# Scores in row halves, probabilities scaled before their transposes, and written-out orders for the first and last batches of a cross-attention

### Which function is being tuned?

```python
def attention(x, latents, mask):                # x: context, latents: layernorm(x of the block)
    x, latents = layer_norm(x, ...), layer_norm(latents, ...)
    q = latents @ Wq                                        # 112 x 512
    k, v = split(concatenate([x, latents], 1) @ Wkv, 2)     # 487 x 512 each
    q, k = l2norm(q) * q_scale, l2norm(k) * k_scale         # per head
    sim = where(full_mask, einsum('bhid,bhjd->bhij', q, k) * 8, -max)
    out = einsum('bhij,bhjd->bhid', softmax(sim), v)
    return layer_norm(out @ Wo, ...)

x = x + tanh(g_xattn) * attention(ctx, layernorm(x), mask)
x = x + tanh(g_ffn) * experts(layernorm(x))
```

### What does the change do?

1. A score product takes a half of the rows: the high parts of both heads of a pair lie in one tile (64 partitions each), the low parts in another, and each head gets three products of 64 rows, given out in turn to the upper and the lower row half. Keys and queries are split by one instruction over 128 partitions instead of two over 64; the copy of the queries to the other side goes.
2. The reciprocals are taken for two heads at a time, and ScalarE scales each head's probabilities before they are transposed. The spreading product, its copy and the multiplication of the output go. The masked scores and the probabilities share one buffer of four heads, the transposed probabilities have eight buffers instead of four, and four heads are attended to at a time instead of two.
3. The first four slots and the last four have written-out orders on every engine; the loop's order is another one too. `Wkv` is loaded and split in two halves; the five key and query products of the first batch go to five different banks; 32 warming products stand ahead of the first keys. The splitting of the first expert's weights goes to the end of the attention's work on VectorE.

```diff
-    def scores(slot, h):
+    def scores(slot, pair):
...
-        wait_for(pe, neg_done, H * b + h - 1)
-        side = h % 2
-        nc.tensor.matmul(bankS[0:S, h % 2, 0:KP], qT[:, par, side, h // 2, :], kT[:, par, side, h // 2, :],
-                         start=True, stop=False)
-        nc.tensor.matmul(bankS[0:S, h % 2, 0:KP], qT_low[:, par, side, h // 2, :], kT[:, par, side, h // 2, :],
-                         start=False, stop=True).then_inc(s_full, 1)
+        wait_for(pe, neg_done, H * b + 2 * pair)
+        for n, (a, k) in enumerate(((0, 0), (1, 0), (0, 1))):
+            for side, rows in enumerate(SIDES):
+                last = nc.tensor.matmul(bankS[0:S, side, 0:KP], qT[rows, par, a, pair, :], kT[rows, par, k, pair, :],
+                                        start=(n == 0), stop=(n == 2), tile_position=(side * DH, 0))
+        last.then_inc(s_full, 2)
...
     def empty_k(slot, t):
-        for side, rows in enumerate(SIDES):
-            last = nc.scalar.activation(kT[rows, par, side, :, t * KR:(t + 1) * KR],
-                                        pieces(KI, KR)(bankT[t_bank_of(f"kT{t}")])[rows], ACT.Copy)
-        last.then_inc(t_high, 1)
+        nc.scalar.activation(kT[:, par, 0, :, t * KR:(t + 1) * KR],
+                             pieces(KI, KR)(bankT[t_bank_of(f"kT{t}")]), ACT.Copy).then_inc(t_high, 1)
...
     def low_k(slot, t):
-        for side, rows in enumerate(SIDES):
-            last = nc.vector.tensor_tensor(kT[SIDES[1 - side], par, side, :, cols], pieces(KI, KR)(bankT[bank])[rows],
-                                           kT[rows, par, side, :, cols].bitcast(F32), ALU.subtract)
-        last.then_inc(t_free[bank], 1)
+        nc.vector.tensor_tensor(kT[:, par, 1, :, cols], pieces(KI, KR)(bankT[bank]),
+                                kT[:, par, 0, :, cols].bitcast(F32), ALU.subtract).then_inc(t_free[bank], 1)
...
+    def scale_p(slot, k, h):
+        b, _, _ = slot.at(k)
+        wait_for(act, rden_done, H // 2 * b + h // 2 + 1)
+        nc.scalar.activation(prob[:, h % 4, :], prob[:, h % 4, :], ACT.Copy, scale=rden[:, h:h + 1]).then_inc(scaled, 1)
...
-    def normalise(slot):
-        nc.vector.tensor_tensor(on[:, :, :], pieces(KI, S)(bankO), rden_rows[:, :, :], ALU.mult).then_inc(on_done, 1)
...
-    def spread_rden(slot):
-        for h in range(H):
-            last = nc.tensor.matmul(bank[rows, c * S:(c + 1) * S], rden[:, h:h + 1].to_broadcast([S, DH]),
-                                    ident[0:S, 0:S], start=True, stop=True, tile_position=(0, (h % 2) * DH))
...
+    def k_bank(slot, m):
+        if not slot.steady and slot.s == -1:
+            return (bankK, bankS[:, 0, :], bankS[:, 1, :], bankP, bankO)[m]
+        return bankK
...
-    sp.dma_start(wkv_raw, Wkv.rearrange("(k p) n -> p k n", p=P)).then_inc(wkv_in, 16)
+    for half in range(2):
+        sp.dma_start(wkv_raw[:, :, half * INNER:(half + 1) * INNER],
+                     Wkv.rearrange("(k p) n -> p k n", p=P)[:, :, half * INNER:(half + 1) * INNER]).then_inc(wkv_in[half], 16)
...
+    def start(a, b, c, d):          # TensorE; every engine has its own start, do and finish
+        warm(26)
+        transpose_x(a, 0)
+        transpose_x(a, 1)
+        warm(6)
+        keys(b, 0)
+        values(b, 0)
+        keys(b, 1)
...
+    def finish(a, b, c, d):         # VectorE, its last lines
...
+        out_rows(c)
+        gate_stats(d)
+        gate_norm(d)
+        low_w2_first()
+        low_w1_first()
```

More of the change, by code:

```diff
@@ L102, in t_before @@
         if slot.steady or 2 <= slot.s <= B - 2:
-            return start + (slot.s - 2) * (len(T_ORDER) // 2)
+            return start + (slot.s - 2) * sum(1 for n in T_ORDER if t_bank_of(n) == bank)
         if slot.s < 2:
@@ L865, in _, with start @@
-            run_slots(act, do)
+            def start(a, b, c, d):
+                high_kv(0)
+                high_x(a, 0)
+                high_x(a, 1)
+                high_kv(1)
+                square_k(b, 0)
+                copy_k(b, 0)
+                high_wq()
+                square_k(b, 1)
+                empty_v(b, 0)
+                copy_k(b, 1)
+                square_k(b, 2)
+                empty_k(b, 0)
+                square_k(b, 3)
+                copy_k(b, 2)
+                empty_v(b, 1)
+                square_k(b, 4)
+                copy_k(b, 3)
+                empty_k(b, 1)
+                copy_k(b, 4)
+                empty_k(b, 2)
+                empty_v(b, 2)
+                high_wo()
+                empty_k(b, 3)
+                empty_q(b)
+                high_x(b, 0)
+                high_x(b, 1)
+                empty_v(b, 3)
+                exp(c, 0)
+                square_k(c, 0)
+                copy_k(c, 0)
+                exp(c, 1)
+                exp(c, 2)
+                scale_p(c, 0, 0)
+                square_k(c, 1)
+                copy_k(c, 1)
+                scale_p(c, 0, 1)
+                empty_v(c, 0)
+                empty_p(c, 0, 0)
+                exp(c, 3)
+                square_k(c, 2)
+                copy_k(c, 2)
+                empty_k(c, 0)
+                scale_p(c, 0, 2)
+                scale_p(c, 0, 3)
+                empty_p(c, 0, 1)
+                square_k(c, 3)
+                copy_k(c, 3)
+                exp(c, 4)
+                exp(c, 5)
+                empty_v(c, 1)
+                square_k(c, 4)
+                empty_k(c, 1)
+                empty_p(c, 0, 2)
+                copy_k(c, 4)
+                empty_k(c, 2)
+                empty_v(c, 2)
+                scale_p(c, 0, 4)
+                empty_k(c, 3)
+                empty_p(c, 0, 3)
+                exp(c, 6)
+                empty_q(c)
+                scale_p(c, 0, 5)
+                exp(c, 7)
+                high_x(c, 0)
+                high_x(c, 1)
+                empty_p(c, 0, 4)
+                scale_p(d, -1, 6)
+                scale_p(d, -1, 7)
+                empty_p(c, 0, 5)
+                exp(d, 0)
+                square_k(d, 0)
+                copy_k(d, 0)
+                exp(d, 1)
+                empty_p(d, -1, 6)
+                empty_v(c, 3)
+                square_k(d, 1)
+                copy_k(d, 1)
+                empty_p(d, -1, 7)
+                exp(d, 2)
+                exp(d, 3)
+                square_k(d, 2)
+                copy_k(d, 2)
+                scale_p(d, 0, 0)
+                scale_p(d, 0, 1)
+                empty_v(d, 0)
+                high_o(d)
+                scale_p(d, 0, 2)
+                empty_k(d, 0)
+                empty_p(d, 0, 0)
+                scale_p(d, 0, 3)
+                square_k(d, 3)
+                copy_k(d, 3)
+                exp(d, 4)
+                empty_v(d, 1)
+                empty_p(d, 0, 1)
+                empty_k(d, 1)
+                square_k(d, 4)
+                empty_k(d, 2)
+                empty_p(d, 0, 2)
+                exp(d, 5)
+                empty_v(d, 2)
+                copy_k(d, 4)
+                scale_p(d, 0, 4)
+                empty_p(d, 0, 3)
+                empty_k(d, 3)
+                empty_p(d, 0, 4)
+                empty_q(d)
+                scale_p(d, 0, 5)
+                exp(d, 6)
+                high_x(d, 0)
+                high_x(d, 1)
+                exp(d, 7)
+                empty_p(d, 0, 5)
+                empty_v(d, 3)
@@ L868, in _ @@
+            run_slots(act, start, do, finish)
             for bank in range(2):
@@ L1235, in _, with scale_latent_rows, start @@
-            run_slots(dve, do)
+            def scale_latent_rows():
+                dve.wait_ge(rows_in, 16 * 4)
+                link(nc.vector.tensor_scalar(lat_w[:, 0, :], lat_w[:, 0, :], TWICE_GAIN, None, ALU.mult))
+            def start(a, b, c, d):
+                norm_begin(a)
+                scale_latent_rows()
+                norm_rows(a)
+                norm_end(a)
+                low_kv(0)
+                low_x(a, 0)
+                low_x(a, 1)
+                low_kv(1)
+                norm_begin(b)
+                sum_squares(b, 0)
+                norm_rows(b)
+                sum_squares(b, 1)
+                unit(b, 0)
+                scale_qk()
+                low_wq()
+                sum_squares(b, 2)
+                low_k(b, 0)
+                norm_end(b)
+                unit(b, 1)
+                sum_squares(b, 3)
+                unit(b, 2)
+                sum_squares(b, 4)
+                low_k(b, 1)
+                mask_row(b)
+                unit(b, 3)
+                low_k(b, 2)
+                unit(b, 4)
+                low_k(b, 3)
+                low_q(b)
+                low_x(b, 0)
+                low_x(b, 1)
+                negated(c, 0)
+                negated(c, 1)
+                norm_begin(c)
+                negated(c, 2)
+                sum_squares(c, 0)
+                divide(c, 0, 0)
+                norm_rows(c)
+                negated(c, 3)
+                sum_squares(c, 1)
```

(272 more changed lines are left out.)

798 lines of the change are left out of this document (393 added, 405 removed).

### What does the profiler show before the change?

The page is one execution under the profiler, slowest core; times in us unless marked ns, Lnnn a source line. Parts: engine busy times, 40 slices in busy tenths (PEclk is TensorE's granted clock), DMA queues, the critical chain, the costliest instruction groups (busy, mean ns, idle before and its releaser), DMA issues.

```text
span 766.5 us, 16665 instructions
## 1 busy us (share of the span) xinstructions
PE 680.5 (89%) x5079; PEld 583.8 (76%) x5079; DVE 639.3 (83%) x1625; ACT 497.2 (65%) x1003; POOL 346.0 (45%) x382
## 2 busy tenths in 40 slices
PE   0689999999999999999999999951199999999993
PEld 0467888888888888888888888741089999999992
DVE  7679999989999999999999997747759888888761
ACT  1468889888898888898898898941014433334420
POOL 1325355546546546556446545311022565444533
PEclk9979999999999999999999999995569999999997
DMA  7301022101101101101100000005001565544422
GB/s 200 98 0 34 28 83 73 46 14 32 44 12 32 44 12 32 44 12 32 39 12 11 18 2 18 19 14 170 0 26 50 134 159 147 147 120 115 104 25 24
DMA packets 29591, 42.61 MB, mean 56 GB/s; under 512 B 3456, under 2 KB 23744, under 8 KB 29440
## 3 DMA queue, kind: packets, MB, share of 16 engines
q1 hardware_dynamic: 23920, 34.78, 14.8%
q0 software_dynamic: 5632, 7.34, 5.9%
HBM read 34.78 MB, written 7.34 MB: 55 GB/s over the span
## 4 chain that ended last, share of the span: by engine, by line
PE 82%; DVE 7%; issue 3%; SPq 2%; ACT 2%; DMA 1%; POOL 1%; DVEq 0%; POOLq 0%; ACTq 0%
PE bankK L407 20%; PE bankV L407 19%; PE bankS L407 10%; PE bankO L1552 7%; PE bankP L1537 7%; PE bankS L1528 4%; PE bankS L1530 3%; PE bankT L1504 3%; DVE hit L1263 2%; PE bankT L1563 2%; PE bankT L1462 1%; DMA b_rows<-in_L_ffn_b_dram 1%; PE bankO L1700 1%; PE bankT L1513 1%; PE bankT L1594 1%
## 5 line engine op out<-in xcount | busy, mean ns | idle before, releaser
L517 POOL TENSOR_TENSOR rnorm<-ss_max,minus_half 122x8 f32<-122x8 f32 (+1 forms) x80 | 135.8, 1697 | 6.7
L407 PE MATMUL bankK<-even 128*122 128x512 f32 x384 | 103.6, 406 | 8.2 <-DVE even L1094 5.8
L407 PE MATMUL bankV<-even 128*122 128x512 f32 x384 | 106.5, 413 | 0.1
L734 ACT ACTIVATE prob<-negs,least 112x488 f32<-112x488 f32 x128 | 89.7, 703 | 25.4 <-DVE least L1026 24.9
L892 ACT ACTIVATE hid<-bankS,b1T 128x448 f32<-128x448 f32 x64 | 40.7, 635 | 97.7 <-PE bankS L407 97.7
L1026 DVE CUSTOM_DVE_ANT_0 negs<-bankS,nm 112x488 f32<-112x488 f32 x128 | 84.1, 658 | 14.3 <-PE bankS L1530 9.2
L407 PEld LDWEIGHTS bankK<-even 128*122 128x122 f32 x384 | 70.2, 187 | 28.8 <-DVE even L1094 6.2
L588 POOL DMA_INDIRECT ex<-tokens_scratch,idx x32 | 42.4, 1324 | 107.0 <-issue 79.0
L1106 DVE TENSOR_TENSOR kT<-bankT,kT 64x488 fp32r<-64x488 f32 x128 | 85.0, 664 | 3.9 <-ACT kT L704 0.7
L407 PEld LDWEIGHTS bankV<-even 128*122 128x122 f32 x384 | 68.8, 189 | 15.4 <-DVE y_o L1055 0.3
L741 ACT ACTIVATE pT<-bankP 122x448 f32<-122x448 f32 x128 | 69.7, 544 | 10.4 <-PE bankP L1537 9.1
(11 more groups left out here) (224 smaller groups left out, 1522.6 us busy)
## 6 DMA issues: line engine op xcount, KB each, us to landing
raw<-in_L_ffn_W_dram SPq DMA_DIRECT2D x16, 1024.0 KB, 5.7
ctx_in<-in_ctx_dram SPq DMA_DIRECT2D x16, 375.0 KB
x_in<-in_x_dram SPq DMA_DIRECT2D x16, 112.0 KB
x_res<-in_x_dram SPq DMA_DIRECT2D x16, 112.0 KB, 2.2
out_dram<-x SPq DMA_DIRECT2D x16, 112.0 KB, 1.9
tokens_scratch<-x SPq DMA_DIRECT2D x16, 112.0 KB, 1.9
raw<-in_L_xattn_Wkv_dram SPq DMA_DIRECT2D x1, 1024.0 KB, 10.7
b_all<-in_L_ffn_b_dram SPq DMA_DIRECT2D x1, 896.0 KB, 5.2
```

The source lines that it names most:

```text
L407: mm = nc.tensor.matmul(out, lhs(a), rhs(b), start=first and n == 0, stop=last and n == 2)
L517: nc.gpsimd.tensor_tensor(rnorm[0:rows, m, :], ss_max[0:rows, m, :], minus_half[0:rows, 0:H], ALU.pow).then_inc(rn_done, 1)
L734: nc.scalar.activation(prob[:, h % 2, :], negs[:, h % 2, :], ACT.Exp, bias=least[:, h:h + 1], scale=-1.0, accum_out=den[:, par, h:h + 1]). ...
```

### How long did it take before?

| | us |
|---|---|
| time, median of 3 runs | 767.14 |
| lowest and highest of them | 766.91 and 768.47 |
| the profiled execution, its own time | 768.66 |
| span of the profiled execution | 766.5 |
| TensorE busy in that span | 680.5 (89%) |
| VectorE busy | 639.3 (83%) |
| ScalarE busy | 497.2 (65%) |
| GpSimd busy | 346.0 (45%) |

### What did the forecast say?

The prediction took TensorE to bound the attention loop. From 767 us it took 20 us for some 14 batches, 5 at the start and 4 net at the end: 738 us, between 723 and 756.

### Faster or slower?

Change in run time: -4.3%.

| | before | after |
|---|---|---|
| time, median (us) | 767.81 (4 runs) | 735.20 (4 runs, 732.68 to 736.76) |
| ratio to before, 95% interval | | 0.957 (0.955 to 0.960) |
| the profiled execution, its own time and span | 768.66, 766.5 | 735.01, 733.2 |
| TensorE busy | 680.5 (89%) | 668.1 (91%) |
| VectorE busy | 639.3 (83%) | 578.3 (79%) |

The change wins 4.3%, 32.6 us. Where it comes from is read at landmarks that both traces have: TensorE's first key product, the query products of a batch, which it runs once in every slot, and its first instruction of the search.

The account below looks back on a forecast made before the run.

Parts of the forecast that it names:

- The loop bound by TensorE: Attention loop: TensorE is busy all of 200 to 300 us at full clock, VectorE at 94%, ScalarE at 87%.
- waits on ScalarE would give back a part: Loop: ScalarE at 94% of the new pace keeps a batch at 27.2 us, where TensorE would need 26.7 us.
- ScalarE's work did stay at 25 us a batch: Loop: ScalarE loses four copies of 0.57 us, gains eight scalings of about that length; its 25 us stay.
- The spreading product, 0.9 us a batch: Loop, TensorE: the spreading product goes, 6.6 us in seven batches or 0.9 us each.
- Another 1.0 us a batch from score products in row halves that run at the same time: Loop, TensorE: a pair's six products take three steps of about 0.25 us instead of about 1.0 us, saving 1.0 us a batch.
- 20 us, 1.4 us each: Attention: a batch goes from 28.6 to 27.2 us, 1.4 us less, for some 14 batches: 20 us.
- 5 us at the start: Start, TensorE idle for 6.7 of 20 us from 20 us on: half weights, five banks and warming win about 5 us.
- 4 us net at the end: End, TensorE busy for 9.6 of 20 us: written-out order may win 6 us, late splitting costs 2, 4 us net.
- The 2 us to be lost to the late splitting of the experts' weights: End: the late splitting of expert weights on VectorE costs 2 us.
- The rival, row halves that run one behind the other (773 us): Loop: a pair needs 1.5 us, 14 batches lose 15 us, ends win 9: about 773 us; slower by over 0.2% 0.11.

### Why the prediction came out right, with terms that were not

The kernel went from 767.8 to 735.2 us, where 738 us had been forecast; but the sum was right because two errors cancelled, and that they did is luck. Of the 33.3 us between the two traces the start won 12.9 us up to the first batch's query products, forecast at 5; the fourteen batches behind them won 13.6 us, forecast at 20; and what follows won the rest, forecast at 4. So the gain has two main causes of about equal size: first products that no longer wait (for a load that they do not need, and for one bank), and a batch that TensorE, which sets the pace, does in 28.26 us instead of 29.20, by the sum of the rows mainly because the spreading product is gone (0.87 us).

**The loop bound by TensorE: right.** It is busy for 100 of 100 us in the loop before and after. (The forecast put a batch before at 28.6 us, 200 us over seven; it took 29.20 us, which is an error of the pace and not of the savings taken off it.) With eight scalings on ScalarE cut to one column, ScalarE fell from 89% to 79% and a batch stayed at 28.26 us. So the forecast that waits on ScalarE would give back a part was wrong. ScalarE's work did stay at 25 us a batch as forecast, but by other terms: a scaling takes 0.70 us, not about 0.57, and the copies of the keys, which the forecast kept, halve (32.0 to 17.2 us in 200 us, 2.1 us a batch). VectorE's relief (94% to 84%) can by the same bound win nothing in the loop; that was not tried.

**The spreading product, 0.9 us a batch: right in size.** It took 0.87 us a batch from its start to the next product's, and it is gone. It was not tried alone; the sum below contains it.

**Another 1.0 us a batch from score products in row halves that run at the same time: this step failed.** The halves do run at the same time, and a pair's six products take 0.85 us from the first start to the next group's, where three steps of 0.25 us had been counted: a batch's scores go from 3.98 to 3.40 us. But the products around them got longer. Ahead of the scores, four transposes that take 0.32 us elsewhere in the loop take 0.48 (twice in a batch), four key transposes 0.51 instead of 0.34, a value group 1.56 instead of 1.47: 0.58 us in a batch. Behind the scores, the four neighbours take 0.06, 0.13, 0.11 and 0.05 us more than the nearest groups without scores ahead of them, about 0.35 us in all. That is some 0.9 us against the 0.58 us saved, so on TensorE the row halves won nothing. That this is the price of the halves, and not a wait, is borne out by two kernels that add eight small products to a batch: with products of 128 rows a batch takes 28.88 us, with products of 64 rows 30.52 us, 0.20 us more for each time in and out. The Trainium skill (TensorEngine Tiling (Array Packing), Key Properties) says that changing the tiling mode drains TensorE; the two kernels agree, and put 0.20 us on it. The weight loads agree too: in the kernel before, behind a value group, the weights of a score are loaded 0.23 us ahead of its product (186.34 and 186.57 us), in the changed kernel only as it starts (both 209.96 us).

All groups of a batch, each from its start to the next one's, give the balance: -0.87 us (spreading), -0.58 (scores), -0.21 (attention products, entered twice instead of four times), +0.35 (key transposes, 1.40 to 1.75), +0.40 (the 54 products of keys, values and queries, 12.9 to 13.3), -0.03 (all others). The sum is -0.94 us, as measured. The lengthening that is left, 0.72 us, is less than 0.9 us; the groups next to the attention products, which are entered less often, got shorter (the twelve output products 1.57 to 1.48 us). The changed kernel with whole-row scores was not built, so the price of the halves in the loop is read from rows and not from a run. Fourteen batches won 13.6 us in all; 20 us, 1.4 us each, had been forecast.

**5 us at the start: well under half of what came, 12.9 us up to the first batch's queries.** The forecast counted only TensorE's idle time from 20 to 40 us. But before 20 us TensorE had run nothing except eight transposes, and the first keys waited until 23.9 us. What they waited for shows on ScalarE before:

```profile
14.63 1.91 ACT L653 ACTIVATE even<-raw 128x2048 fp32r<-128x2048 f32 x1 [12.61 <-DMA raw<-in_L_xattn_Wkv_dram]
21.00 1.06 ACT L655 ACTIVATE wq<-raw 128x1024 fp32r<-128x1024 f32 x1 [4.46 <-DMA raw<-in_L_xattn_Wq_dram]
21.96 1.03 ACT L673 ACTIVATE even<-bankT 128x487 fp32r<-128x487 f32 x2
```

ScalarE stood 4.5 us before the load of Wq, which the first keys do not need, with the splitting of x, which they need, behind it in the same queue. With only that place put back, the changed kernel takes 741.65 us, 6.5 us more; with only the first batch's five products back in one bank, 740.53 us, 5.3 us more, since each product then waits for the copy of the one before. With both put back, Wkv loaded and split in one piece and no warming products, the kernel takes 743.10 us, 7.9 us more, which is less than the two alone add up to: they hide one another. Its first queries stand at 39.58 us, against 28.16 us in the changed kernel and 41.06 us before, so nearly all of the lead at that place is of these four parts. What the halves of Wkv or the warming do alone was not tried, nor were the written-out orders.

**4 us net at the end: 5.9 us came, from the slot behind the loop's last to the search, of which a batch's share of the loop's gain is about 1 us.** The 2 us to be lost to the late splitting of the experts' weights are there: VectorE splits from 484.89 to 489.30 us, two instructions of 2.28 us, while the last logits are out of their bank at 487.3 us and the search waits for VectorE; before, its first instruction of the search followed the logits at once (522.05 and 522.08 us). This is read from the traces; no run took the end apart.

The rival, row halves that run one behind the other (773 us), did not come about, since two products start together.

### What carries over to other kernels?

Count a row-half product with its entry and exit: where single groups of them stand between whole-row products on a TensorE that is always busy, about 0.2 us a time can take back all that the overlap saves, so put such groups next to each other (a small product of 64 rows right behind other 64-row products cost no more than one of 128 rows) or leave them whole. At the start of a kernel, look at what each engine, which takes its instructions in the order they were given, stands before, not at TensorE's idle share: one splitting that waits for a load nobody needs yet held up everything behind it for some 6 us. And before work is moved between engines, test which one sets the pace by making the other's instruction tiny, with its waits kept.

### What did the runs show of the hardware that was not expected?

A pair's six score products, given out as three of one row half and three of the other instead of in turn, still started in twos, and the six still took 0.85 us.

TensorE's granted clock at the start differs between executions of the same early program. From 35 to 40 us the changed kernel, the one with the other score order (the same start), and the one without warming, in this order:

```profile
35.00:40.00 5.00, 4.41 (x20) 3.56 (x20) 1.79 (x3) 1.00 (x2) 0.00 (x0) 0.66 0.00 0
```

```profile
35.00:40.00 5.00, 4.32 (x27) 3.25 (x28) 3.12 (x7) 2.21 (x5) 0.00 (x0) 1.00 0.00 0
```

```profile
35.00:40.00 5.00, 3.42 (x14) 2.51 (x15) 3.91 (x8) 1.85 (x4) 3.31 (x4) 1.00 0.00 0
```

The first had been busy for 2.82 of the 5 us before and fell to a mean of 0.66, partly at the lower level of 1.2 GHz; the second had been busy for 2.67 of 5 us and stayed at 2.4 GHz. Its queries of the second batch come 1.5 us sooner after those of the first (24.5 us instead of 26.0 us).

In the kernel without the warming products the granted clock reads 1.00 from 15 to 50 us. Yet its first groups of six products are slow, and then fast:

```profile
23.32 2.92 PE L405 MATMUL bankK<-even 128*122 128x512 f32 x6 [7.44 <-DVE even L1289]
26.03 2.76 PE L405 MATMUL bankV<-even 128*122 128x512 f32 x6
28.59 1.59 PE L405 MATMUL bankK<-even 128*122 128x512 f32 x6
```

In the changed kernel the first two of these groups take 1.94 and 1.56 us. So at a kernel's start the granted clock alone does not tell TensorE's speed, and durations have to be read beside it. By these rows the warming saves some 2.2 us of product time; but its last 12 products also stand ahead of the first keys, which start at 18.18 us where the low part of x is done at 17.25 us. What it is worth in the end was not tried.
